# Expert results laid out token by token in device memory, and a finer last output

## The diff under test

A row of the results' tensor was numbered (tile, choice, token) and is now numbered (tile, token, choice). The lists of rows are worked out accordingly on VectorE (one operation more ahead of the token list, one fewer at the end), and `results_back` reads with the matching pattern. The SBUF side of these loads, the scattered stores and `combine` are as they were. The last of the four output transfers, of four tiles, becomes two of two tiles.

```diff
--- before.py
+++ after.py
@@ -296,12 +296,13 @@
                 for par in range(2):
                     n = len([i for i in range(nb) if i % 2 == par])
                     sp.wait_ge(sem(f"y_out{l}_{par}"), 16 * n)
-                rows = YS[l][0:NTOK * top].rearrange("(u p) d -> p u d", p=TQ)
+                rows = YS[l][0:NTOK * top].rearrange("(t p k) d -> p t k d", p=TQ, k=top)
                 step = 1 if l == 0 else 2
                 for t in tiles[::step]:
                     if l == 0 and t >= 8:
                         sp.wait_ge(sem("y_used0"), top * ((t - 8) // 2 * 2 + 2))
-                    load(results(l, t, step)[0:TQ], rows[:, t * top:(t + step) * top, :], f"y_back_{t // step % 8}")
+                    load(results(l, t, step)[0:TQ].rearrange("p (t k) d -> p t k d", k=top), rows[:, t:t + step],
+                         f"y_back_{t // step % 8}")
 
             sp.wait_ge(sem("y_ready0"), NB0)
 
@@ -325,11 +326,12 @@
             tokens_out(1, XN, "ln_out", lambda q: 5 * NQ + 1, [NQ - 1])
             results_back(1, TOP1, NB1)
 
-            for q in range(NQ):
-                sp.wait_ge(sem("y_used1"), TOP1 * QUAD * (q + 1))
-                t = slice(q * QUAD, (q + 1) * QUAD)
+            outs = [(0, 4), (4, 4), (8, 4), (12, 2), (14, 2)]
+            for t0, n in outs:
+                sp.wait_ge(sem("y_used1"), TOP1 * (t0 + n))
+                t = slice(t0, t0 + n)
                 load(out[t].rearrange("b p d -> p b d"), X[0:TQ, t, :], "out_done")
-            sp.wait_ge(sem("out_done"), 16 * NQ)
+            sp.wait_ge(sem("out_done"), 16 * len(outs))
 
 
         @block.gpsimd
@@ -1217,17 +1219,17 @@
                 link(nc.vector.tensor_scalar(t, u, 1.0 / top, 0.5 / top - 0.5, ALU.mult, ALU.add))
                 link(nc.vector.tensor_scalar(t, t, ROUND, None, ALU.add))
                 link(nc.vector.tensor_scalar(t, t, -ROUND, None, ALU.add))
+                link(nc.vector.scalar_tensor_tensor(out=u, in0=t, scalar=-float(top), in1=u, op0=ALU.mult, op1=ALU.add))
                 link(nc.vector.scalar_tensor_tensor(out=t, in0=t, scalar=float(TQ), in1=p1, op0=ALU.mult, op1=ALU.add))
                 link(nc.vector.tensor_scalar(t, t, -1.0, 0.0, ALU.add, ALU.max))
                 nc.vector.tensor_copy(TOK[:, 0:nb], t).then_inc(sem("rows_known"), 1)
                 link(nc.vector.tensor_scalar(spare, CST[:, C_IOTA:C_IOTA + nb], float(P), CST[:, C_PART:C_PART + 1],
                                              ALU.mult, ALU.add))
-                link(nc.vector.tensor_scalar(spare, spare, float(NTOK * top), None, ALU.add))
-                link(nc.vector.scalar_tensor_tensor(out=u, in0=u, scalar=float(TQ), in1=p1, op0=ALU.mult, op1=ALU.add))
+                link(nc.vector.tensor_scalar(spare, spare, float(NTOK * top - 1), None, ALU.add))
+                link(nc.vector.scalar_tensor_tensor(out=u, in0=t, scalar=float(top), in1=u, op0=ALU.mult, op1=ALU.add))
                 link(nc.vector.tensor_scalar(p1, p1, 0.0, None, ALU.is_equal))
                 link(nc.vector.tensor_tensor(spare, spare, p1, ALU.mult))
                 link(nc.vector.tensor_tensor(u, u, spare, ALU.add))
-                link(nc.vector.tensor_scalar(u, u, -1.0, None, ALU.add))
                 nc.vector.tensor_copy(PAIR[:, 0:nb], u).then_inc(sem("rows_known"), 1)
                 if l:
                     block_experts(ebf)
```

## The program it belongs to

```python
# first layer (the second: top 4 of 16, another expert function)
topv, topi = jax.lax.top_k(logits, TOPK)
probs = jax.nn.softmax(topv, axis=-1)
out = jnp.zeros_like(x)
for e in range(E):
    we = jnp.sum(probs * (topi == e), axis=-1)
    y = _expert_ffn(x, w1[e], b1[e], w2[e], b2[e], wg[e], bg[e], w3[e], b3[e])
    out = out + we[..., None] * y
...
x = x + jnp.tanh(g_ffn[0]) * _L0_ffn_ref(_layernorm(x, axis=-1), ...)
```

## Where the time went without the edit

| | |
|---|---|
| Median of three runs | 1574.83 us (1574.01 to 1575.09) |
| The profiled execution's own time | 1573.98 us |
| Span of its profile | 1572.0 us |
| PE (TensorE) busy | 1352.4 us (86%) |
| DVE (VectorE) busy | 860.1 us (55%) |
| Chain that ended last, by engine | PE 61%, DVE 25%, issue 6%, DMA 3%, SPq 2% |
| Hardware DMA queue | 53040 packets, 67.81 MB |
| Loads of results, second layer | 8 of 800 KB |
| Loads of results, first layer | 16 of 200 KB |
| Output | 4 of 400 KB |

### Profiler output for the unedited kernel

How to read it: one execution, slowest core, us unless ns; L and a number is a source line. 1 busy time by engine, 2 the same in 40 slices (tenths; PEclk the granted TensorE clock), 3 DMA queues, 4 the chain that set the end, 5 groups by cost and what they waited for, 6 DMA issues and landing times.

```text
span 1572.0 us, 26375 instructions
## 1 busy us (share of the span) xinstructions
PE 1352.4 (86%) x9414; PEld 837.3 (53%) x9415; DVE 860.1 (55%) x1721; ACT 501.4 (32%) x1074; POOL 562.9 (36%) x568
## 2 busy tenths in 40 slices
PE   7999999999956999999997799899998428999970
PEld 3666666666643555555554455555554314666650
DVE  4566666616563000000002699999999595555546
ACT  2343343332211222222221333334443213444430
POOL 4232230301003111111113366777677234555540
PEclk8999999999967999999998899999998558999995
DMA  8210000012071000000002600000000501222226
GB/s 270 64 29 19 19 19 19 11 45 87 22 268 43 20 27 21 26 23 23 23 20 94 222 20 20 20 20 20 20 21 11 182 1 61 77 80 78 77 73 197
DMA packets 62413, 94.10 MB, mean 60 GB/s; under 512 B 6672, under 2 KB 43352, under 8 KB 62352
## 3 DMA queue, kind: packets, MB, share of 16 engines
q1 hardware_dynamic: 53040, 67.81, 13.7%
q0 software_dynamic: 9312, 25.44, 5.3%
HBM read 75.59 MB, written 17.63 MB: 59 GB/s over the span
## 4 chain that ended last, share of the span: by engine, by line
PE 61%; DVE 25%; issue 6%; DMA 3%; SPq 2%; ACT 1%; POOL 1%; DVEq 0%; POOLq 0%; ACTq 0%
PE PS L1800 7%; PE PS L2010 7%; PE PS L1812 7%; PE PS L1841 7%; DVE head_max L1328 5%; DVE work L1304 4%; PE PS L1528 3%; PE PS L1690 3%; PE PS L1443 3%; PE PS L1454 3%; PE PS L1678 2%; PE PS L1589 2%; PE PS L1549 2%; DVE work L1305 2%; DVE arena L1335 2%
## 5 line engine op out<-in xcount | busy, mean ns | idle before, releaser
L515 POOL TENSOR_TENSOR arena<-arena,head_sum 121x800 f32<-121x800 f32 (+1 forms) x96 | 182.6, 1922 | 109.6 <-DVE head_sum L1312 108.9
L369 POOL DMA_INDIRECT work<-tokens,token_of_row x97 | 94.2, 971 | 273.0 <-PE PS L1787 257.7
L1249 DVE TENSOR_TENSOR work<-work,PS 128x512 f32<-128x512 f32 x32 | 22.0, 688 | 233.4 <-PE PS L1812 233.4
L376 POOL DMA_INDIRECT pairs_y<-work,pair_of_row x97 | 95.7, 987 | 142.8 <-ACT work L744 141.9
L964 DVE TENSOR_REDUCE neg_max<-PS 100x2 f32<-100x722 f32 x128 | 114.7, 908 | 56.0 <-PE PS L1528 55.0
L1800 PE MATMUL PS<-arena,work 128*128 x516 | 130.5, 385 | 0.0
L2010 PE MATMUL PS<-arena,work 128*128 x260 | 123.9, 599 | 0.0
L1812 PE MATMUL PS<-arena,work 128*128 x256 | 121.5, 596 | 0.0
L1841 PE MATMUL PS<-arena,work 128*128 x256 | 115.1, 592 | 0.0
L1528 PE MATMUL PS<-arena 32*100 32x361 f32 x512 | 108.8, 504 | 2.7 <-DVE neg_max L964 1.7
L1443 PE MATMUL PS<-arena 128*128 128x361 f32 x256 | 96.1, 508 | 15.4 <-DMA arena<-in_L_xattn_wk 7.8
(11 more groups left out here) (281 smaller groups left out, 2543.4 us busy)
## 6 DMA issues: line engine op xcount, KB each, us to landing
arena<-in_L_ffn_w SPq DMA_DIRECT2D x40, 512.0 KB, 9.1
arena<-in_ctx_t SPq DMA_DIRECT2D x32, 361.0 KB, 3.0
arena<-in_L_ffn_wg SPq DMA_DIRECT2D x8, 1024.0 KB, 8.0
arena<-pairs_y SPq DMA_DIRECT2D x8, 800.0 KB
arena<-in_L_ffn_w SPq DMA_DIRECT2D x16, 256.0 KB, 8.6
tokens<-arena SPq DMA_DIRECT2D x8, 400.0 KB
work<-pairs_y SPq DMA_DIRECT2D x16, 200.0 KB
arena<-in_L_xattn_w SPq DMA_DIRECT2D x2, 1024.0 KB, 9.8
```

The source lines that it names most:

```text
L376: nc.gpsimd.indirect_dma_start(out=YS[l], out_offset=bass.IndirectOffsetOnAxis(ap=PAIR[:, i:i + 1], axis=0), in_=wk(3584 + (i % 2) * D, D) ...
L515: nc.gpsimd.tensor_tensor(e, e, r.to_broadcast([kn, H, TQ // 2]), ALU.mult).then_inc(sem("p_done1"), 1)
```

## Expected

The prediction took the tail to be bound by memory reads, with VectorE taking over after the change. Terms 8.3 + 0.7 + 3 - 0.4 = 11.6 us off 1574.83 gave 1563.2 us, range 1559.5 to 1570.

## On the chip

About level: a run takes 0.31% less time than it did.

The changed kernel takes 1570.49 us (median of 17 runs, 1564.63 to 1576.13), the kernel before 1574.55 us (17 runs, 1571.42 to 1580.26) in the same comparison. The ratio is 0.9969, 95% interval [0.9957, 0.9982]: faster by 2.8 to 6.8 us, where 11.6 us were forecast. 1570.49 lies just outside the range that was given.

What follows compares the result with a forecast made beforehand.

Steps and rivals of the forecast that it cites:

- the first layer's 3 us: Read-back of layer 0's results: 2 KB pieces give back 2.5 us, with an earlier first landing about 3.
- DMA engines 0.68 busy, hence room that longer pieces fill: Final reads of results: 224 GB/s at share 0.68 with 1 KB pieces; 4 KB pieces should reach about 350 GB/s.
- the yardstick: First expert layer's weight loads, rows of 2 KB, 371 GB/s at share 1.04, compared with the final reads.
- VectorE takes over: At the end, 800 KB arrive in 2.3 us, below VectorE's 3.26 per tile pair; 26.1 us nearly without a gap.
- The term of 8.3 us: Final reads and additions: VectorE finishes at about 1559.6 instead of 1567.9, 8.3 us saved.
- The first landing: Second layer's read-back: first pair lands about 4.6 us after 1528.9 instead of 7.3.
- The small terms: Final output transfer about 0.7 us less; routing about 0.2 us more in each layer.
- Half a last output: Final transfer, 4.1 us to the kernel's end, carries half the bytes: about 0.7 us less.
- The added operation in routing: One more small VectorE operation ahead of the token list in each layer, about 0.2 us each.
- The rival in which few engines halve 224 GB/s: Final reads: long pieces spread badly over DMA engines, adding some 20 us, 1595; chance of slower 0.03.

## Review

### Why the prediction was right in direction and wrong in size

**The main cause.** The change made the pieces of each read four times as long, and the read-back went only from 224 to 242 GB/s, because what held it down was that each load fills 100 of the 128 partitions, and not the length of the pieces. With the old 1 KB pieces loaded onto 128 partitions the rate was 349 GB/s; with the new 4 KB pieces on 128 it was 412, and on 100 it was 242. So the piece is worth 8% at 100 partitions, and the partitions 56% with the old pieces. Single packets took nearly as long on 100 as on 128 partitions (46 and 51 ns with 1 KB, 159 and 161 with 4 KB); what differs is that ten DMA engines carry them instead of sixteen. So the kernel gained 4.1 us (1574.55 to 1570.49) where 11.6 were forecast: the second layer's reads got 1.8 us shorter and not 8.3, and the first layer's 3 us did not appear.

**The step that failed: DMA engines 0.68 busy, hence room that longer pieces fill.** The prediction took the engines' share of 0.68 during the reads, against 1.04 during the weight loads, as room, and put it down to pieces of 1 KB against 2 KB. The share hardly moved with the pieces (0.64 with 4 KB). It is close to 10/16: loads that fill 128 partitions show 1.10 with 1 KB and 1.03 with 4 KB, and ten sixteenths of that are 0.69 and 0.64. So ten engines work all the time, at a packet every 46 ns (1 KB) or 159 ns (4 KB), and six have nothing to do. The Trainium skill, "DMA: Bandwidth & Descriptors", section "Why a DMA increments its semaphore by 16 and not by 1", states that the number of engines is the largest one up to 16 that divides the slowest dimension of both sides, and names 10 for 100 partitions. The trace agrees, with a share of 0.64 against 0.625 and ten packets of 4 bytes for each such transfer against sixteen for each load on 128 partitions. The weight loads that served as the yardstick differ from the reads in two things, piece and partitions, and the prediction saw one. Nor were all their rows 2 KB: of the 2068 data packets from 460 to 470 us 512 have 1 KB, and these took 46 ns, as those of the reads did, against 84 ns for 2 KB. That is 22.3 and 24.4 GB/s for one engine, so the trace of the kernel before already held that twice the piece is worth 9%.

**The number of engines is not all of it.** With each read cut into partitions 0 to 95 and 96 to 99, all 16 engines were busy (share 1.03), and the rate stayed at 241 GB/s: 4 KB packets took 281 ns instead of 159. With 112 partitions they took 238 ns (280 GB/s), with 128 partitions 161 ns (412). Reading another tensor instead, an input or rows written long before, was no faster (218 to 247 GB/s), so it is not the tensor that is read. Why sixteen engines take longer for each packet when a load fills fewer than 128 partitions stays open: the number of partitions also changes which rows each engine reads and where it writes them, and no run took the two apart. The Trainium skill, "SBUF — State Buffer", section "Door 1: The DMA port swizzle", puts partitions 0 to 63 behind 8 of the 16 ports for transfers, at about 27 GB/s each, some 218 together. An estimate from that figure for 96 partitions, of which 64 lie there, is 218 / (64/96) = 327 GB/s at most; the trace lies lower, at 241. That ports are the reason was not shown by a run.

**"VectorE takes over" was right, on a condition that was not met.** Forecast was that reads of 800 KB in 2.3 us would leave VectorE as the limit, with 26.1 us of additions without gaps and about 34 us from the first read to the end (4.6 to the first landing, 26.1 of additions, 3.4 for the last output). In the changed kernel VectorE still waited for nearly every pair, and that stretch took 41.0 us against 43.1. Where the reads filled 128 partitions, bringing other rows than the sum needs, VectorE ran 25.42 us without a gap and the stretch took 33.3 us with 4 KB pieces and 35.0 with 1 KB (1.2 of these 1.7 us lie in the last output, which only the first of the two runs splits). The term of 8.3 us measured 1.8.

**The first landing did not come sooner.** It was forecast 4.6 us after the first read, and came after 7.4, as before (7.3). On 128 partitions it came after 5.0 us (4 KB pieces) and 5.4 (1 KB).

**The first layer's 3 us came to nothing measurable.** VectorE's first four additions took 3.9 us where about 1.7 were forecast, and 3.94 with the first layer's layout put back; they even began 0.5 us later than before (857.33 instead of 856.82) and ended 0.16 us later. These reads too go to 100 partitions; the first layer was not tried on 128. Between the two traces before and after, the second attention began 1.4 to 2.2 us earlier, because the weight load issued behind these reads landed in 3.88 us instead of 5.38 (4.4 to 7.6 in all four traces with the old layout, 3.9 to 5.7 in the six with the new one). Nearly all of that lead was gone by its end. From 900 to 1200 us TensorE was busy for 271 us and the granted clock was 1.00 in both; between 1200 and 1220 us, with gaps in its work, the mean clock was 0.53 of full speed instead of 0.74, that is, more of the stretch at 1.2 GHz than at 2.4. From the first layer's read-back to the second's, four traces with the old layout there took 674.9 to 678.1 us and six with the new one 674.6 to 676.0.

**The small terms.** Half a last output gave 0.3 us rather than 0.7 between the two traces before and after. Over all traces the end behind VectorE's last addition took 2.9 to 3.8 us in the seven with the split output and 4.1 to 4.2 in the three without, so 0.3 to 1.2 us. The added operation in routing costs the 0.2 us that was forecast (in the first layer it starts at 483.28 and the next one at 483.50). The rival in which few engines halve 224 GB/s was priced too low, at some 20 us: eight reads of 800 KB take 29 us at 224 GB/s, so half the rate adds 29. It did not occur.

**What stays open.** The two traces before and after differ by 2.1 us, all of it behind the first read of the second layer's results. The comparison of 17 runs each gives 2.8 to 6.8. With the first layer put back as before, the time was 0.9982 [0.9965, 1.0] of the kernel before, an interval that overlaps that of the full change and reaches to no change at all, so it doesn't say how much either layer gives. Where the rest lies was not found; single executions of either kernel spread over some 9 to 12 us.

### What to carry to other kernels

Before a low share of the DMA engines is read as room, ask how many of them the transfer uses at all: a flat 0.64 to 0.68 was ten full engines out of 16. The length of single packets tells: 1 KB took 46 ns in the slow reads and in the fast weight loads alike. Compare the rate with a transfer of the same number of partitions, not with the fastest one on the page, and change one of piece and partitions at a time. Where a buffer has partitions to spare, a load onto all 128 of them can be worth more than longer pieces: 349 GB/s with 1 KB pieces on 128 against 242 with 4 KB pieces on 100. A kernel that also brings the right rows that way was not built.

### What the hardware showed that was not expected

- Sixteen busy engines moved no more than ten: with each read cut into partitions 0 to 95 and 96 to 99, 241 GB/s at a share of 1.03 against 242 at 0.64. A full share doesn't mean a full rate; the packets took 281 ns instead of 159.
- The last sixteen partitions make most of the difference: 4 KB pieces ran at 242 GB/s on 100 partitions with ten engines, at 280 on 112 and at 412 on 128, both with sixteen.
- A lead of 2 us in front of a stretch of 350 us was gone at its end, where TensorE's granted clock was lower (0.53 against 0.74 in the same 20 us). Over all ten traces the time between VectorE's first two additions of the attention output there goes with the clock granted in between: 20.0 us at 0.91, 20.7 to 20.9 at 0.75, 21.2 at 0.68 and 22.0 at 0.53 to 0.54.
